# The causal mask moved from TensorE into VectorE's row maxima, and three normalisations moved to ScalarE

## The edit

The mask is no longer added in PSUM by a matmul of a bf16 identity with a bf16 mask. VectorE's `maxima` takes, instead of one reduction over all heads of a unit, one `tensor_tensor_reduce` per head: it adds a mask row (the mask in the first 128 columns, zeros behind) to the scores, multiplies by -1, writes that back to PSUM and keeps the minimum. The three normalisations of an attention batch (batches 2 to 7 for `xn`, 0 to 6 for the others) run on ScalarE as scale times x plus bias; GpSimd computes the bias, minus the mean times the inverse deviation, in two more instructions each. They stand behind the fourth, seventh and fifth exponential of groups 2, 2 and 3.

```diff
 def scores(b, g, u):                                   # TensorE
-                for bank, js in zip(banks, heads_of):
-                    nc.tensor.matmul(bank[:, :, 0:P], ident_bf[:, :],
-                                     mask_bf[:, :].unsqueeze(1).broadcast_to([P, len(js), P]),
-                                     start=True, stop=False, skip_group_check=True)
...
-                                            km[0:ROWS, g, js[0]:js[-1] + 1, P * t:T],
-                                            start=False, stop=True, skip_group_check=True)
+                                            km[0:ROWS, g, js[0]:js[-1] + 1, P * t:T], start=True, stop=True)
 def maxima(b, g, u):                                   # VectorE
-                src = ps_a[u % 2][:, 0:len(heads) * pitch].rearrange("p (h k) -> p h k", k=pitch)[:, :, 0:width]
-                nc.vector.tensor_reduce(negmax[:, g % 2, t, heads[0]:heads[0] + len(heads)], src, AX.X, ALU.max,
-                                        negate=True).then_inc(maxes_done, 1)
+                dve.sem_inc(wait_carrier[0], 1)
+                for i, j in enumerate(heads):
+                    head = ps_a[u % 2][:, i * pitch:i * pitch + width]
+                    last = nc.vector.tensor_tensor_reduce(head, head, mask_row[:, 0:width], -1.0, -MASKED,
+                                                          ALU.add, ALU.min, negmax[:, g % 2, t, j:j + 1])
+                last.then_inc(maxes_done, 1)
 def iteration(b, tail, stage, stage_norm):             # VectorE
-                            if g == 2 and stage_norm:
-                                dve.wait_ge(misc_ready, use("xT") + 1)
-                                normalise(0, b + 2, x_tile(b + 2), xn, xn_ready)
-                            if g == 3 and tail:
-                                normalise(2, b - 1, x_tile(b - 1), xf, xf_ready)
...
-                            if g == 2 and tail:
-                                normalise(1, b - 1, tile_in(att), attn_n, attn_normed)
 # ScalarE
+            def normalise(i, count, tiles, dst, done):
+
+                act.wait_ge(offsets[i], count + 1)
+                for t in range(NT):
+                    last = nc.scalar.activation(dst[:, t, :], tiles(t), ACT.Identity, bias=nbias[:, i, t:t + 1],
+                                                scale=rstd[:, i, t:t + 1])
+                last.then_inc(done, 1)
...
+                        if v == 3 and g == 2 and stage_norm:
+                            act.wait_ge(misc_ready, use("xT") + 1)
+                            normalise(0, b + 2, x_tile(b + 2), xn, xn_ready)
+                        if v == 6 and g == 2 and tail:
+                            normalise(1, b - 1, tile_in(att), attn_n, attn_normed)
+                        if v == 4 and g == 3 and tail:
+                            act.wait_ge(x2_ready, b)
+                            normalise(2, b - 1, x_tile(b - 1), xf, xf_ready)
 def inverse_deviation(i, count):                       # GpSimd
+                nc.gpsimd.tensor_scalar(minus_mean[:, i, :], mv[:, i, :, 0], -1.0, 1.0, ALU.mult, ALU.mult
+                                        ).then_inc(eps_added[i], 1)
...
+                nc.gpsimd.tensor_tensor(nbias[:, i, :], minus_mean[:, i, :], rstd[:, i, :], ALU.mult
+                                        ).then_inc(offsets[i], 1)
+                pool.wait_ge(offsets[i], count + 1)
```

More of the change, by code:

```diff
@@ L152, in block_kernel @@
         cst = sb("cst", [P, NCONST])
-        ident_bf = sb("ident_bf", [P, P], BF16)
-        mask_bf = sb("mask_bf", [P, P], BF16)
+        mask_row = sb("mask_row", [P, T])
         sel = sb("sel", [P, (NP - 1) * P], F32R)
@@ L198, in block_kernel @@
         rstd = sb("rstd", [P, 4, NT])
+        minus_mean = sb("minus_mean", [P, 4, NT])
+        nbias = sb("nbias", [P, 4, NT])
         xfT_hi = [sb(f"xfT_hi{i}", [P, T], F32R) for i in range(2)]
@@ L261, in block_kernel @@
         rstds = [sem(f"rstds{i}") for i in range(4)]
+        offsets = [sem(f"offsets{i}") for i in range(4)]
         xn_ready, attn_normed, x2_ready, xf_ready = sem("xn_ready"), sem("attn_normed"), sem("x2_ready"), sem("xf_ready")
@@ L811, in gate_exponentials, with x_tile, tile_in @@
                 nc.scalar.activation(ge, ge, ACT.Exp).then_inc(gate_exp, 1)
+            def normalise(i, count, tiles, dst, done):
[4 more added lines that the diff above has]
+                last.then_inc(done, 1)
+            def x_tile(b):
+                return lambda t: xall[:, tile_of(b, t), :].rearrange("p a c -> p (a c)")
+            def tile_in(buf):
+                return lambda t: buf[:, t, :]
             def split_experts(part):
@@ L822, in split_experts, with iteration @@
                 nc.scalar.activation(dst, src, ACT.Identity).then_inc(weights_hi, 1)
-            def iteration(b, tail, stage):
+            def iteration(b, tail, stage, stage_norm):
                 def use(name):
@@ L860, in _ @@
             act.wait_ge(const_in, 80)
-            nc.scalar.activation(ident_bf[:, :], cst[:, IDENT:IDENT + P], ACT.Identity).then_inc(small_hi, 1)
-            nc.scalar.activation(mask_bf[:, :], cst[:, MASK:MASK + P], ACT.Identity).then_inc(small_hi, 1)
+            nc.scalar.activation(mask_row[:, 0:P], cst[:, MASK:MASK + P], ACT.Identity).then_inc(small_hi, 1)
+            nc.scalar.activation(mask_row[:, P:T], cst[:, SEL:SEL + T - P], ACT.Identity, scale=0.0).then_inc(small_hi, 1)
             nc.scalar.activation(col[:, 5:6], col[:, 0:1], ACT.Identity, scale=col[:, 4:5]).then_inc(small_hi, 1)
@@ L872, in _ @@
             place_shift(0, 0)
[L873 to L876, removed]
+            iteration(0, tail=False, stage=True, stage_norm=True)
+            with act.Fori(1, B - 2) as b:
+                iteration(b, tail=True, stage=True, stage_norm=True)
+            iteration(B - 2, tail=True, stage=True, stage_norm=False)
+            iteration(B - 1, tail=True, stage=False, stage_norm=False)
             def silu_tile(b, p, par):
@@ L1162, in iteration @@
                         if m == 2:
-                            if g == 2 and stage_norm:
-                                dve.wait_ge(misc_ready, use("xT") + 1)
-                                normalise(0, b + 2, x_tile(b + 2), xn, xn_ready)
-                            if g == 3 and tail:
-                                normalise(2, b - 1, x_tile(b - 1), xf, xf_ready)
+                            pass
                         if m == 3:
@@ L1201, in _ @@
             normalise(0, 1, x_tile(1), xn, xn_ready)
+            dve.wait_ge(small_hi, 3)
             for u in range(NU):
@@ L1303, in inverse_deviation @@
                                         ).then_inc(eps_added[i], 1)
-                pool.wait_ge(eps_added[i], count + 1)
+                nc.gpsimd.tensor_scalar(minus_mean[:, i, :], mv[:, i, :, 0], -1.0, 1.0, ALU.mult, ALU.mult
+                                        ).then_inc(eps_added[i], 1)
+                pool.wait_ge(eps_added[i], count * 2 + 2)
                 nc.gpsimd.tensor_tensor(rstd[:, i, :], ve[:, i, :], halfneg[:, :], ALU.pow).then_inc(rstds[i], 1)
                 pool.wait_ge(rstds[i], count + 1)
+                nc.gpsimd.tensor_tensor(nbias[:, i, :], minus_mean[:, i, :], rstd[:, i, :], ALU.mult
+                                        ).then_inc(offsets[i], 1)
+                pool.wait_ge(offsets[i], count + 1)
             def place_v(s, g, number):
```

## What the kernel has to compute

```python
scores = jnp.einsum('bqhd,bkhd->bhqk', q, k) * attn_scale[0]
mask = _chunk_mask(T, CHUNK)
scores = jnp.where(mask[None, None], -jnp.inf, scores)
attn = jax.nn.softmax(scores, axis=-1)
...
x = x + _layernorm(attention(_layernorm(x)))
x = x + _layernorm(experts(_layernorm(x)))
# _layernorm: (x - mean) / sqrt(var + eps) along the channels
```

## The kernel as it stood

| | |
|---|---|
| median of 3 runs | 637.0 us (636.8 to 640.47) |
| the profiled execution | 639.86 us, span 637.9 us |
| TensorE busy (matmul) | 575.9 us, 90% |
| VectorE busy | 461.9 us, 72% |
| ScalarE busy | 359.3 us, 56% |
| GpSimd busy | 306.8 us, 48% |

### Its profile

How to read it: one execution, slowest core, us unless ns; L and a number is a source line. 1 busy time by engine, 2 the same in 40 slices (tenths; PEclk the granted TensorE clock), 3 DMA queues, 4 the chain that set the end, 5 groups by cost and what they waited for, 6 DMA issues and landing times.

```text
span 637.9 us, 12163 instructions
## 1 busy us (share of the span) xinstructions
PE 575.9 (90%) x3466; PEld 372.7 (58%) x3466; DVE 461.9 (72%) x894; ACT 359.3 (56%) x642; POOL 306.8 (48%) x449
## 2 busy tenths in 40 slices
PE   3588999999999999999999998878998879999993
PEld 2355555555555555555565554446877568888882
DVE  2876666976976976976966866775697977767764
ACT  3056776676676676676676664535557345555551
POOL 5724444544544544544543543433564445555653
PEclk9679999999999999999999997859999979999997
DMA  8421322332332332332332333011102011011001
GB/s 255 114 40 20 84 65 60 83 96 59 82 94 58 82 94 58 82 94 58 83 94 59 83 104 111 17 50 55 33 1 83 0 51 49 1 50 49 16 2 33
DMA packets 29933, 41.45 MB, mean 65 GB/s; under 512 B 7344, under 2 KB 12112, under 8 KB 29776
## 3 DMA queue, kind: packets, MB, share of 16 engines
q1 hardware_dynamic: 29904, 41.11, 24.1%
HBM read 13.56 MB, written 14.94 MB: 45 GB/s over the span
## 4 chain that ended last, share of the span: by engine, by line
PE 56%; DVE 18%; issue 9%; ACT 7%; POOL 5%; DMA 2%; SPq 2%; ACTq 0%; DVEq 0%; POOLq 0%
PE ps_o L543 10%; PE ps_b L527 10%; PE ps_a L497 8%; PE ps_a L453 4%; PE ps_a L455 4%; PE ps_a L454 4%; DVE negmax L990 3%; PE ps_a L491 3%; DVE after L952 3%; DVE bst L942 2%; ACT pt L800 2%; PE ps_o L453 2%; PE ps_o L454 2%; PE ps_o L455 2%; POOL rstd L1305 2%
## 5 line engine op out<-in xcount | busy, mean ns | idle before, releaser
L800 ACT ACTIVATE pt<-ps_b 128x512 f32<-128x512 f32 (+1 forms) x352 | 190.6, 558 | 122.9 <-PE ps_b L527 118.4
L990 DVE TENSOR_REDUCE negmax<-ps_a 128x2 f32<-128x1024 f32 (+2 forms) x192 | 196.6, 1040 | 55.4 <-PE ps_a L497 52.8
L527 PE MATMUL ps_b<-qd,km 104*128 104x256 f32 (+3 forms) x512 | 156.3, 368 | 8.4 <-ACT pt L800 4.6
L527 PEld LDWEIGHTS ps_b<-qd,km 104*128 104x128 f32 x512 | 86.7, 198 | 88.2 <-ACT pt L800 43.1
L497 PE MATMUL ps_a<-km,qd 96*128 96x512 f32 (+1 forms) x352 | 131.0, 448 | 6.0 <-DMA km<-qk_split 6.0
L1428 POOL TENSOR_TENSOR km<-pt,km 128x512 fp32r<-128x512 f32 x72 | 93.4, 1298 | 87.3 <-ACT km L890 86.2
L1328 POOL TENSOR_SCALAR_AFFINE_SELECT pt<-pt 64x512 f32<-64x512 f32 x128 | 88.3, 690 | 71.7 <-ACT pt L800 51.7
L543 PE MATMUL ps_o<-pt,vaug 128*32 128x512 f32 (+3 forms) x1024 | 99.0, 462 | 1.7 <-POOL pt L1333 1.7
L883 ACT ACTIVATE pt<-ps_a,b13c 128x512 f32<-128x512 f32 x72 | 49.2, 685 | 62.1 <-PE ps_a L455 61.9
L1223 DVE SCALAR_TENSOR_TENSOR pt<-ps_a,b13c,pt 128x512 f32<-128x512 f32 x64 | 47.7, 746 | 38.3 <-PE ps_b L665 28.2
L491 PE MATMUL ps_a<-mask_bf,ident_bf 128*128 128x128 bf16 (+2 forms) x352 | 63.7, 257 | 9.3 <-DVE negmax L990 8.5
(11 more groups left out here) (143 smaller groups left out, 755.8 us busy)
## 6 DMA issues: line engine op xcount, KB each, us to landing
o_kept<-o_raw SPq DMA_DIRECT2D x32, 256.0 KB, 2.0
qd<-qk_split SPq DMA_DIRECT2D x32, 128.0 KB
km<-qk_split SPq DMA_DIRECT2D x128, 32.0 KB
qd<-qk_split SPq DMA_DIRECT2D x32, 64.0 KB
km<-qk_split SPq DMA_DIRECT2D x128, 16.0 KB
oT_in<-o_kept SPq DMA_DIRECT2D x8, 256.0 KB, 3.3
after<-inv_kept SPq DMA_DIRECT2D x8, 256.0 KB, 3.3
xfT_kept<-xfs_hi SPq DMA_DIRECT2D x8, 256.0 KB, 2.1
```

What stands on the lines that cost most here:

```text
L527: last = nc.tensor.matmul(bank[:, i * width:i * width + width], km[0:ROWS_SHIFTED, g, j, P * k:P * k + P], qd[0:ROWS_SHIFTED, g, 0:width], ...
L800: nc.scalar.activation(pt[:, k, heads[0]:heads[0] + len(heads), T - width:T], src, ACT.Exp).then_inc(exps_done, 1)
L990: nc.vector.tensor_reduce(negmax[:, g % 2, t, heads[0]:heads[0] + len(heads)], src, AX.X, ALU.max, negate=True).then_inc(maxes_done, 1)
```

## On the chip

New time over old: 1.0785, so slower.

The changed kernel takes 687.3 us (686.24 to 690.99 in 4 runs) against 637.16 us before: a ratio of 1.0785, 95% interval [1.0731, 1.0839]. It is slower by about 50 us.

The account below looks back on a forecast made before the run. VectorE was to replace TensorE as attention's bound, at 59 to 63 us per 60, or minus 6 to plus 19 us, with perhaps 1 us in each of 7 batches on ScalarE: 645 us, 620 to 668 in 8 of 10 cases.

Parts of the forecast that it names:

- Perhaps 1 us in each of 7 batches: In attention, ScalarE's normalisations hold up exponentials behind GpSimd's inverse deviation, perhaps 1 us in each of 7 batches.
- VectorE becomes the bound: In attention, VectorE replaces TensorE as bound: 59 to 63 us per 60 us now, at minus 6 to plus 19 us.
- The maxima were to grow by 79 to 105 us: VectorE's maxima in attention: 512 new instructions take 277 to 303 us against 198, 79 to 105 more.
- the fixed part: Each new VectorE maxima instruction: 0.2 to 0.25 us beyond its elements, including up to 0.05 for handing out the minimum.
- The 55.5 us called waits for scores: VectorE's idle time in attention: waits for scores are 55.5 us of 385, or 8.6 per 60.
- The relief by the moved normalisations: On VectorE, the 80 moved normalising instructions, at up to 0.48 us each, take away about 30 us.
- These two would give back 33 us: TensorE's chain in attention: mask matmuls 5.9% and moved normalisation 2.8% alone give back 8.7% of 385 us, about 33.
- the sign: Direction for the whole kernel: slower by over 1% 0.52, within 1% 0.18, faster by over 1% 0.30.
- The strongest way to the other side: New VectorE instruction costs at most 0.15 us beyond elements, its waits shrink, most of TensorE's 5.9% is kept: 620 us.

## Afterwards

### Why the prediction failed: slower, but not mainly by VectorE

**The main cause.** The moved normalisation of the attention output makes ScalarE wait in the middle of a group's exponentials for a bias that GpSimd has not computed yet. TensorE then has no exponential to go on from: in the batch looked at it stood still for 3.06 us, and its granted clock then was 0.50 for 8 us. This makes about half of the 50 us. With that one normalisation back on VectorE the kernel took 663.6 us instead of 687.3 (1.0393 and 1.0785 of the kernel before on the same chip); with it two exponentials later on ScalarE, where the bias is nearly always there, 661.7 us (1.0343). The three normalisations moved alone, with the mask left on TensorE, took 672.0 us against 638.2 before, the larger part of the loss; the mask moved alone took 650.6 us. What the other two normalisations cost, about 12 us, was not taken apart.

**"Perhaps 1 us in each of 7 batches" for ScalarE: the term that was mis-sized.** The prediction saw this wait and gave it 7 us. The three normalisations alone cost 34 us, though with the mask left on TensorE the wait was indeed 8.8 us in 7 batches, 1.3 each. What failed is that the loss was priced as the wait's own length. The 1.65 us of work behind it holds up the next exponential and so TensorE too. With the mask moved as well the wait grew to 16.2 us, 2.3 a batch: VectorE's longer maxima come ahead of the bias in GpSimd's order. And the prediction has no term for the granted clock: with needless matmuls in the gap and ScalarE's wait unchanged the kernel took 675.3 us instead of 687.3, and the 8 us after the gap ran at 1.00 and not at 0.50. The order could be read before the change: GpSimd's inverse deviation ended at about 212.7 us in a batch of the kernel before whose eighth exponential of that group began at 211.86, so a ScalarE that needs it ahead of that exponential must wait. The Trainium skill ("TensorE: Matmul & The Clock Gate", section "HAM oscillation — how this bites in real kernels") describes a loop in which a wait in every turn throws TensorE back to half its clock each time; there it is a wait for a DMA. The trace agrees, with a wait for another engine in DMA's place: in six batches a gap of 3.03 to 3.07 us with a stretch at 0.50 behind it, and a mean clock of 0.86 from 60 to 360 us.

**"VectorE becomes the bound": wrong for the full change.** The forecast was 53 to 57 us of VectorE work per 60 us, 59 to 63 with waits that remain; measured are 39.73 busy from 180 to 240 us, less than the 45.18 of before. The maxima were to grow by 79 to 105 us; with the mask moved alone VectorE's busy time grew by 43.1 us. The elements were priced well, but the fixed part was taken from one lone instruction's length, 0.2 us and more, with up to 0.05 us for handing out the minimum that no row shows. In a row each head follows the last by 0.65 us for 512 columns and 0.25 us for 128, so 1.04 ns a column and 0.12 us fixed, and the read of the minimum runs under the next head. (The 55.5 us called waits for scores hold 2.7 us of other idle time, which changes little.) The Trainium skill ("VectorE: DVE Perf Modes", section "Two Vector instructions with no wait between them") says that an operation which hands out its accumulator is two instructions. The trace agrees, with 512 of each; that the second, of 142 ns, costs a chain of them nearly nothing is read from the trace. The relief by the moved normalisations, forecast at about 30 us, was 25.6.

**VectorE as a rival in part.** Locally it does hold TensorE up. With the mask alone TensorE waited 17.2 us for maxima from 60 to 360 us, before 5.3, and the clock fell to 0.95 on average. The mask moved alone cost about 12 us, 4.6 of them in the first 77 us and not explained; for it the prediction had the sign right.

**"These two would give back 33 us."** The mask matmuls' 5.9% and the moved normalisation's 2.8% of the chain of waits were taken as time that a removal returns, and no more. On balance nothing came back: with the mask matmuls gone and VectorE busy 43 us longer the kernel lost 2.1%, though TensorE's own busy time fell from 575.9 to 564.9 us. With the mask matmuls run beside the changed maxima the full change took 697.8 us against 687.3, with intervals that overlap. What the mask matmuls alone are worth stays open, since no run drops them without the longer maxima.

**The strongest way to the other side**, at 620 us, asked for a new instruction that costs no more than 0.15 us beyond its elements and for VectorE's waits to shrink with it. The instruction costs only 0.12. With the mask alone VectorE's idle time ahead of the maxima shrank too, from 55.5 to 36.9 us, and the kernel still took 650.6 us; in the full change it grew to 87.2. So the price of the instruction wasn't what decided.

### What to carry to other kernels

Before moving work to an engine that feeds TensorE step by step, look up in the trace when its inputs are ready against the place in that engine's order where it will stand; a wait there stops everything behind it. Price a gap of TensorE by the gap and by what the granted clock does afterwards, and look for a place in the order before looking for fewer instructions. A chain of equal instructions is priced by the distance of their starts, not by the length of one.

### What the runs showed that was not expected

- A gap of 3.06 us in TensorE was followed by 8 us at half clock in one batch, and the needless matmuls that filled it kept the clock at 1.00: 675.3 against 687.3 us.
- The clock also falls behind a shorter stop: with the mask alone it averaged 0.58 over the 4 us behind a stop of 1.58 us, and with the normalisations alone it was at 0.50 for 6 us behind one of 1.85 us.
- Four normalising activations of 128 columns take ScalarE 1.65 us; VectorE took 1.11 us for the four of x and 1.81 for those of the attention output.
